# Gathers of the first two sums by destination: waiting for additions two groups behind instead of three

## The edit

In passes 0 and 1 a group of gathers g waited, from g = 3, for the eight additions of slot group g-3. Now it waits, from g = 4, for those of slot group g-2. Group 3 loses its wait. Pass 2 is as before: its distance of 6 is above `FREE_GROUPS`.

```diff
@@ -69,7 +69,7 @@
 QUEUE = 4
-GATHER_LAG, GATHER_LAG_TYPED = 3, 6
+GATHER_LAG, GATHER_LAG_TYPED, FREE_GROUPS = 2, 6, 4
 SQ = -(-SLOT_GROUPS * SG // P)
@@ -730,7 +730,7 @@
                     n = TILE_GROUPS * k + g
                     if n >= QUEUE:
                         pool.wait_ge(tiles_ready, n - QUEUE + 1)
-                    if g >= lag:
+                    if g >= max(lag, FREE_GROUPS):
                         pool.wait_ge(acc_done, ACC_ZEROS * (k + 1) + SG * (SLOT_GROUPS * k + g - lag + 1))
                     for j in range(SG):
                         t = g * SG + j
```

## The program it belongs to

```python
edge_index = jnp.stack([src, dst])          # dst is sorted
x = _layernorm(x + L0(x, edge_attr, ...))   # edge attention
x = _layernorm(x + L1(x, edge_index, ...))  # bilinear messages

def _gin_conv(x, src, dst, eps, wa, ba, wb, bb, n_nodes):
    agg = jax.ops.segment_sum(x[src], dst, num_segments=n_nodes)
    h = (1.0 + eps) * x + agg
    h = jax.nn.relu(h @ wa + ba) @ wb + bb
    return h
h = jax.nn.relu(_gin_conv(x, src, dst, eps1, w1a, b1a, w1b, b1b, n))
h = _gin_conv(h, src, dst, eps2, w2a, b2a, w2b, b2b, n)
x = _layernorm(x + jax.nn.log_softmax(h, axis=1))

x = _layernorm(x + L3(x, src, dst, edge_type, ...))  # gated update, again a sum by dst
```

## Baseline

| | |
|---|---|
| time, median of 3 runs | 5418.07 us (5415.65 to 5432.5) |
| the profiled execution's own time | 5416.43 us |
| span of the profile | 5414.6 us |
| DVE busy | 3471.4 us (64%) |
| POOL busy | 3261.3 us (60%) |
| PE busy | 3212.3 us (59%) |
| ScalarE (ACT) busy | 1661.8 us (31%) |
| gathers of pass 0 | from 2719.6 us to about 3340 us |
| gathers of pass 1 | 3493.4 to 4112.4 us |

### One profiled run, no edit

One profiled execution on the slowest core, in us unless ns is written; L12 is line 12 of the kernel. 1 busy time (PEld: TensorE's weight loads), 2 busy tenths in 40 slices (PEclk: granted clock), 3 DMA queues, 4 the chain that ended last, 5 costly groups with the idle time before them and its releaser, 6 DMA issues. The chain is left out here.

```text
span 5414.6 us, 55564 instructions
## 1 busy us (share of the span) xinstructions
PE 3212.3 (59%) x12357; PEld 2385.0 (44%) x12357; DVE 3471.4 (64%) x5640; ACT 1661.8 (31%) x4307; POOL 3261.3 (60%) x2803
## 2 busy tenths in 40 slices
PE   7999999997344443499823223623224536556686
PEld 3444445444344443488722223522224425545633
DVE  8999999998855554388833335534336934444678
ACT  4666666665311111144410000300001421111144
POOL 5777777776378888788856563156552355555200
PEclk9999999999755555699955566755656755565698
DMA  3111111111433343222100000300000410000022
GB/s 105 44 43 45 47 43 44 45 43 27 133 58 58 58 62 50 43 56 54 44 15 5 5 6 3 104 5 5 5 5 2 112 35 5 5 5 6 2 67 62
DMA packets 373585, 211.71 MB, mean 39 GB/s; under 512 B 105770, under 2 KB 343662, under 8 KB 373442
## 3 DMA queue, kind: packets, MB, share of 16 engines
q1 hardware_dynamic: 254162, 190.55, 12.3%
q0 software_dynamic: 119296, 19.68, 6.1%
HBM read 151.70 MB, written 58.34 MB: 39 GB/s over the span
## 5 line engine op out<-in xcount | busy, mean ns | idle before, releaser
L1273 PE MATMUL ps<-arena 128*128 128x128 f32 x2976 | 653.9, 405 | 1066.7 <-DVE arena L1751 600.7
L1273 PEld LDWEIGHTS ps<-arena 128*128 128x128 f32 x2976 | 602.8, 307 | 1106.3 <-issue 1094.3
L737 POOL DMA_INDIRECT extra<-x_t,srci x784 | 760.5, 970 | 544.5 <-DVE arena L1768 279.6
L1177 PE MATMUL ps<-edge_in,wl 17*128 17x512 f32 x784 | 701.9, 1073 | 18.0 <-DVE arena L1543 8.9
L721 POOL DMA_INDIRECT sums<-cmb,sidx x392 | 613.2, 1564 | 133.3 <-issue 118.5
L737 POOL DMA_INDIRECT extra<-h_t,srci x392 | 369.8, 943 | 413.2 <-issue 293.3
L683 POOL DMA_INDIRECT xg<-in_x,xidx x392 | 479.9, 1224 | 210.3 <-issue 116.0
L670 POOL DMA_INDIRECT ft_t<-fts,fidx x392 | 507.5, 1295 | 143.4 <-issue 120.3
L1768 DVE TENSOR_TENSOR arena<-arena,ps 128x128 f32 x1488 | 425.9, 286 | 254.6 <-issue 81.3
L983 ACT ACTIVATE ps<-extra 128x16 f32 x1392 | 164.2, 169 | 1310.5 <-issue 793.9
L1742 DVE TENSOR_TENSOR arena<-ps,relp 128x1024 f32<-128x1024 f32 x186 | 226.7, 1219 | 486.1 <-remote 457.1
(11 more groups left out here) (223 smaller groups left out, 6115.7 us busy)
## 6 DMA issues: line engine op xcount, KB each, us to landing
edge_in<-far_row SPq DMA_DIRECT2D x98, 256.0 KB
ain<-in_src_row SPq DMA_DIRECT2D x56, 448.0 KB
sums<-zero SPq DMA_DIRECT2D x132, 144.0 KB
arena<-rel_t SPq DMA_DIRECT2D x63, 256.0 KB
x_t<-yout SPq DMA_DIRECT2D x28, 448.0 KB, 3.4
xin<-x_t SPq DMA_DIRECT2D x28, 448.0 KB, 4.3
extra<-x_t,srci POOLq DMA_INDIRECT x784
ain<-x_t SPq DMA_DIRECT2D x28, 448.0 KB, 5.5
```

Source lines behind the costliest of these rows:

```text
L737: pool.indirect_dma_start(dy[:, t, :], None, table, bass.IndirectOffsetOnAxis(ap=srci[:, t:t + 1], axis=0)).then_inc(d_gathered[n % QUEUE] ...
L1177: last = pe.matmul(ps[k][:, h * ET:(h + 1) * ET], wl[:, (k * CH + h) * P:(k * CH + h + 1) * P], eft[b][:, :], start=True, stop=True)
L1273: last = pe.matmul(slot_sums(k, n)[:, j * P:(j + 1) * P], oneh[b][:, j * P:(j + 1) * P], placed[b][:, j * P:(j + 1) * P], start=True, stop ...
```

## Measured

New time over old: 1.0245, so slower.

The changed kernel takes 5549.29 us (median of 8 runs, 5538.27 to 5560.2) against 5416.86 us before (8 runs, 5402.02 to 5432.5): ratio 1.0245, 95% interval 1.0227 to 1.0262. The profiled spans are 5539.6 and 5414.6 us.

A forecast was written before the change was run, and what follows sets the result against it. The prediction took a serial loop of gathers, copy, placing and additions to bind early in each pass. Its terms, 64 + 5 - 6 - 10, gave 53 us a pass, 105 us for two, hence 5520 us, range 5430 to 5590.

The forecast's parts named there:

- the first wait: Start of each pass: the first wait, for additions 2 rather than 1, costs some 5 us once.
- The loop's time: Early in a pass: gather, copy, place, additions, next gather run serially, 18.5 us a group against 12.7.
- The number of turns: While slot group n uses tile group n, the loop binds for about 11 groups: 11 x 5.8 = 64 us a pass.
- the old pace: Before the change, early and late: three groups, then a POOL wait for DVE, 38.1 us for three, 12.7 us a group.
- The late part: Later in a pass: the old cycle returns, and about 6 us and another 10 us come back.
- the old cycle: Later in a pass: DVE still needs one POOL pause for every three slot groups, as before the change.
- stalls that the early pauses absorb: DVE stalls taken up by the more frequent early POOL pauses: another 10 us off the loss a pass.
- DVE's lead: End of POOL's gathers: DVE is one slot group further on, which gives back about 6 us a pass.
- The other side: Rival: pauses end DVE's stalls, 34 late groups near 10 us gain 85 us a pass, about 5355 us; faster 0.18.

## Looking back

### Why the prediction was right

The forecast was 5520 us, from 5418 us before, and 5549.3 us was measured. The direction and the mechanism, a loop through gathers, copy, masking and additions, came out as forecast. The errors of size in its terms all had the same sign, so that the two passes lost 127 us and not 105.

**The main cause.** In the first 15 tile groups of a pass a slot group needs the tile group of its own number. With a distance of two, the gathers of group n+1 wait for the additions of slot group n-1, and those stand in DVE's program behind the masking of slot group n, which needs the gathers of group n. So one group is gathered, copied, masked and added before the next may start: 18.6 us a group (2781.66, 2800.26 and 2818.84 us are three starts in a row) instead of 12.4 (136.1 us for eleven groups). That costs 70 and 69 us in the two passes; the first wait adds 6 and 5 us, and the rest of each pass gives 10 and 13 us back. Two kernels with one half of the change each show that the loss sits there: with the distance of two only in groups 4 to 14 the kernel took 5549.0 us, with the distance of two only from group 15 on 5408.3 us, beside 5549.3 us for the full change and 5416.9 us before (5423.3 us in the runs beside these two).

**The loop's time** was forecast as 18.5 us and measured as 18.6. It could be read before the change, from a group's first gather (2769.83 us) to the end of the additions that DVE makes behind the masking of that group's rows (2788.3); these are the additions of the slot group before it, since the program has them in this order. That the two agree to 0.1 us is partly luck. The 18.5 us held a pause of 0.82 us before the eighth addition, which the loop does not have (its eight additions run through in 3.21 us), and left out the step from the last addition to the next gather, 0.77 us in the changed kernel (2799.49 to 2800.26). The start of gathers, not the length of their bars, is what to read: the bars of a group of the changed kernel end at 2828.52 (2827.58 + 0.94), and ScalarE copies the rows at 2829.99. The Trainium skill, Perfetto Trace Analysis, section "DMA Instruction — SWDGE (GPSIMD)", says that such a bar ends when the descriptors are generated and not when the data have moved; by that rule the copy must come later than the last bar, and here it comes 1.5 us later.

**The number of turns**, about 11, was right: POOL waits before each of the groups 5 to 15 by 8.8 to 9.1 us, and the starts of 4 and 15 lie 206.2 us apart. Taking 5.8 us a group gave 64 us; measured were 6.4 and 6.3 us. The term was too small by 6 and 5 us. Of this most is the old pace: 38.1 us for three groups, 12.7 us a group, was taken for eleven groups, but before the change these eleven held three long pauses (before groups 7, 10 and 13 in pass 0), not three and two thirds, and took 12.4 us a group in pass 0 and 12.5 in pass 1. The 38.1 us are also not the late cycle, as the forecast had them: that takes 39.0 us (3261.76 to 3300.71 us).

**The first wait** was forecast at 5 us and measured as 5.6 and 5.3 us.

**The late part.** The forecast was that the old cycle returns and that 16 us a pass come back (6 because DVE ends one slot group further on, 10 for stalls that the early pauses absorb). Measured from group 15 to the last addition: 9.9 and 12.7 us less. The cycle did return, three groups and a 9.4 us pause. The 10 us for absorbed stalls were a guess without a row behind it, and the 16 us came out 6 and 3 us too large. Inside the loop DVE has no such stall at all (before, three of them, 26.1 us, in groups 4 to 15), but there the loop sets the time. From group 15 on, DVE stood still before its one-hot 12 times for 179.7 us before and 11 times for 159.9 us after (pass 0), so something was absorbed. How the 9.9 us divide between DVE's lead, these stalls, and where the cut at group 15 falls between two pauses, the runs do not show. The terms, measured, are 70.1 + 5.6 - 9.9 and 68.9 + 5.3 - 12.7 us, against 64 + 5 - 16: 65.8 and 61.4 us for the 53 forecast, 127 for 105 in both passes.

**The other side**, that more pauses would free DVE and bring the late groups near 10 us, did not happen. DVE gets through three slot groups for a pause whether the distance is two, three or four (a pause every 39 us in all of them), so the number of pauses late in a pass did not rise.

**The pauses are needed, though.** With POOL's wait for the additions taken out of both passes, DVE got one slot group done in 44.8 us while POOL gathered, and the kernel took 5662 us in one run, against 5423 us before the change. So the wait costs when it closes a loop with the data, and pays where it only gives DVE its turns.

### What to carry to other kernels

When a wait paces one engine behind another, write down the other dependences of the same turn before shortening it: what the later engine needs from the earlier one, in program order, may turn a pacing wait into a serial loop. Read the loop's length from the trace, from the issue of one transfer to the end of the work behind it, and count for how many turns the data dependence is tight; here it was 11 of 49, and the same wait was harmless, even worth 0.3%, in the others. A wait that looks like idle time can be what lets another engine run: take it out once and measure.

### What the runs showed of the hardware

While POOL issues indirect gathers back to back, two things slow down beside it, and both recover when it pauses. The length of DVE's own instructions is not among them: 1.22 us for a one-hot and 0.29 us for an addition in either state.

The first is DVE's instruction sequencer. Its register operations (DVEq) at the line of the additions, kernel before, late in pass 0 (count: min/median/max ns), first in the 9 us after a POOL pause, then further into the same burst:

```profile
L1768 DVEq FUSED_REGOPS  x14: 46/46/53, 3262.1 to 3270.9; - x14
```

```profile
L1768 DVEq FUSED_REGOPS  x2: 699/699/699, 3272.3 to 3275.1; - x2
```

46 ns become 699 ns. In the changed kernel, where POOL pauses after each group, the 72 such operations between 2790 and 2960 us stay fast:

```profile
L1768 DVEq FUSED_REGOPS  x72: 46/46/53, 2795.2 to 2947.9; - x72
```

The second is larger, and it is where DVE stands still before its one-hot: TensorE's signal comes late. The one-hot of a slot group waits for the products of the slot group two before it, counted by `slot_ps`. TensorE's rows in that burst of the kernel before (timeline):

```profile
3268.12 3.68 PE L1273 MATMUL ps<-arena 128*128 128x128 f32 x16 [1.95 <-issue]
3277.35 3.78 PE L1273 MATMUL ps<-arena 128*128 128x128 f32 x16 [5.55 <-issue]
```

The one-hot that starts at 3295.59 needs the first of these two rows, which is over at 3271.8 us. The trace records no increment of `slot_ps` then; it records three at 3295.45, 3295.55 and 3295.64 us, DVE goes on from its wait at 3295.48, and POOL's last gather of the burst had ended at 3291.42. Early in the same burst an increment came 0.01 us after its product (3264.47 us for an end at 3264.46). In all nine such stops of pass 0 from 3010 us on, the trace has an increment 0.03 us before DVE goes on, 11.1 to 15.0 us after TensorE's last product. This is what "remote" stands for in these rows: a signal so late that the profile ties it to no instruction. About a tenth of the increments are missing from the trace (337 of 372 are there), so a single one proves little, but nine in a row do. In the kernel without the wait, where POOL did not pause, DVE went on once every 44.8 us in the middle of pass 0, 27 to 30 us after TensorE's last product.

The slow register operations begin 9 to 11 us into a burst late in a pass and 17 to 18 us into one early in it; the loop's bursts are 9.7 us long. The Trainium skill, SBUF — State Buffer, section "Who interferes with whom", has DVE and GpSimd block each other for whole instructions over a shared port pair when DVE is in a 2-port mode, and says that a DVE instruction with at most one input in SBUF, outside these modes, does not contend. Each of the three DVE instructions here has one input in SBUF and one in PSUM, and their bars are not longer, so the trace agrees and gives no sign of that lock. What delays the sequencer and the signals, and why only some way into a burst, stays open; no run here tells.
